# Down-weight jobs moved between stages and engines, and a new order of products in the output stage

## The diff under test

Jobs 0 to 5 move into the first stage: their raw block and signs get two buffers each in the space of the later sums t2 and t4 of the normalized tokens, and GpSimd makes their sums. The other 26 run with pairs 9 to 34, and their sums are made by VectorE, two after c21 of one pair and two after u2 of the next. The output stage takes its products in the order p1, p2, p3, p6, p5, p7, p4, with the loads of Wo, the partial sums and the finished blocks to match; its store buffers grow from four to eight. Three loads of attention blocks are issued a pair earlier, and the last group of the down stage takes its first two banks through three quarters of the sum before the fourth quarter. Cut to its core:

```diff
-J0 = 6
+NKV = 6
+J0 = 9
...
-PROD2 = ["p1", "p2", "p6", "p7", "p5", "p4", "p3"]
+PROD2 = [["p1", "p2", "p3", "p6", "p5", "p7", "p4"],
+         ["p1", "p2", "p6", "p7", "p5", "p4", "p3"]]
...
-EMIT = dict(p2=0, p5=1, p4=2, p3=3)
-SUMS = dict(p6=0, p7=1, p5=2)
+EMIT = [dict(p2=0, p5=1, p7=2, p4=3), dict(p2=0, p5=1, p4=2, p3=3)]
+LOWER = [("p7", "p4"), ("p5", "p4")]
+RIGHT = [("p5", "p7"), ("p5", "p3")]
+SUMS = [dict(p3=0, p6=1, p5=2, p7=3), dict(p6=0, p7=1, p5=2)]
 KT = [1, 4]
+LAST = [(b, kt) for b in range(2) for kt in range(3)] + [(0, 3), (1, 3)] + [
+    (b, kt) for b in range(2, 8) for kt in range(4)]
...
+        def job_raw(k, half):
+            slab, kb0 = (r0, 64 + 8 * (k % 2)) if k < NKV else (r1, 42)
+            return part(slab, kb0 + 4 * half, 4 * KB, BF16)
+
+        def job_sign(k, kb0, n):
+            slab, base = (r0, 96 + 8 * (k % 2)) if k < NKV else (r1, 50)
+            return part(slab, base + kb0, n * KB, FP8)
+
+        def jf(k, name):
+            return job_sign(k, JFPOS[name], 1)
...
-        s_st = [part(r1, 85 + i, KB, BF16) for i in range(4)]
+        s_st = [part(r1, 81 + i, KB, BF16) for i in range(8)]
         wo_b = [part(r0, 16 * i, 16 * KB, BF16) for i in range(6)]
-        wd = [part(r0, k, 8 * KB, FP8) for k in (0, 8, 16, 24, 32, 40, 64, 72)]
+        wd = [part(r0, k, 8 * KB, FP8) for k in (0, 8, 64, 72, 32, 40, 16, 24)]
...
+        def job_of(g):
+            return g - J0 + NKV if J0 <= g < J0 + NJ - NKV else None
...
-                        for b in range(8):
-                            bank_free(stage, pi, tq, b)
-                            for kt in range(n_kt):
-                                if b == 0:
-                                    e.wait_ge(h_in[(h0 + kt) % 4], 16 * ((h0 + kt) // 4 + 1))
-                                w = second_operand(stage, pi, tq, kt)
-                                mm = bank_product(b, h0 + kt, w, kt == 0, kt == n_kt - 1)
-                            mm.then_inc(mm2_s, 1)
+                        for b, kt in LAST:
+                            if kt == 0:
+                                bank_free(stage, pi, tq, b)
+                            if b == 0:
+                                e.wait_ge(h_in[(h0 + kt) % 4], 16 * ((h0 + kt) // 4 + 1))
+                            w = second_operand(stage, pi, tq, kt)
+                            mm = bank_product(b, h0 + kt, w, kt == 0, kt == n_kt - 1)
+                            if kt == n_kt - 1:
+                                mm.then_inc(mm2_s, 1)
...
+                if k == 2:
+                    e.wait_ge(jsg_s, 2 * NKV)
+                elif k == 3:
+                    for i in range(2):
+                        e.wait_ge(j_out[i], 16 * (NKV // 2))
...
+            def job_sum(k, i):
+                if i == 0:
+                    e.wait_ge(jsg_s, 2 * (k + 1))
+                else:
+                    e.wait_ge(jt_s, 4 * k + i)
+                out, one, two = [("t1", "b12", "b11"), ("t2", "b22", "t1"),
+                                 ("t4", "b21", "t2"), ("t3", "b22", "b12")][i]
+                e.tensor_tensor(jf(k, out), jf(k, one), jf(k, two), ALU.subtract,
+                                saturate=False).then_inc(jt_s, 1)
...
+                if job_of(g - 2) is not None:
+                    job_sum(job_of(g - 2), 2)
+                    job_sum(job_of(g - 2), 3)
...
                 c21(g)
+                if job_of(g - 1) is not None:
+                    job_sum(job_of(g - 1), 0)
+                    job_sum(job_of(g - 1), 1)
                 if g < NQ:
                     attn_mult(g, 1)
                 c12(g)
...
+            def emit_s(p, pos, bank, acc):
+                n = EMIT[0][p] * 16 + pos
+                k = n % 8
+                if n >= 8:
+                    e.wait_ge(s_out[k], 16 * (n // 8))
+                e.tensor_tensor(s_st[k], bank, acc, ALU.add).then_inc(se_s, 1)
...
+            for pi, p in enumerate(PROD2[0]):
+                for pos in range(16):
+                    if p == "p1":
+                        continue
+                    tq, b = pos // 8, pos % 8
+                    bank = BK[b]
+                    e.wait_ge(mm2_s, 8 * group(0, pi, tq) + b + 1)
+                    if p == "p2":
+                        e.wait_ge(eva_s, pos + 1)
+                        if pos == 0:
+                            e.wait_ge(rel_s, 4 * NU)
+                            e.wait_ge(a11_out[0], 16 * (NPAIR // 2))
+                            e.wait_ge(a11_out[1], 16 * (NPAIR // 2))
+                        emit_s(p, pos, bank, acc1[pos])
+                    elif p == "p3":
+                        if pos == 0:
+                            e.wait_ge(j_out[0], 16 * (NJ // 2))
+                            e.wait_ge(j_out[1], 16 * (NJ // 2))
+                        e.tensor_tensor(acc3[pos], bank, acc1[pos], ALU.add).then_inc(evd_s, 1)
+                    elif p == "p6":
+                        e.wait_ge(evd_s, sums_before(0, "p3", 0) + pos + 1)
+                        e.tensor_tensor(acc3[pos], bank, acc3[pos], ALU.add)
+                        e.tensor_tensor(acc1[pos], bank, acc1[pos], ALU.add).then_inc(evd_s, 1)
+                    elif p == "p5":
+                        e.wait_ge(evd_s, sums_before(0, "p6", 0) + pos + 1)
+                        emit_s(p, pos, bank, acc3[pos])
+                        e.wait_ge(se_s, EMIT[0]["p5"] * 16 + pos + 1)
+                        e.tensor_tensor(acc3[pos], bank, acc1[pos], ALU.add).then_inc(evd_s, 1)
+                    elif p == "p7":
+                        e.wait_ge(evd_s, sums_before(0, "p5", 0) + pos + 1)
+                        emit_s(p, pos, bank, acc3[pos])
+                        e.tensor_tensor(acc1[pos], bank, acc1[pos], ALU.add).then_inc(evd_s, 1)
+                    else:
+                        e.wait_ge(evd_s, sums_before(0, "p7", 0) + pos + 1)
+                        emit_s(p, pos, bank, acc1[pos])
+                    if b >= 4:
+                        if p == "p2" and tq == 1:
+                            wo_sum(b - 4)
+                        elif p == "p3":
+                            wo_sum(4 * tq + b)
+                        elif p == "p6" and tq == 0:
+                            wo_sum(8 + b)
...
+            def sign_job(k, half):
+                if half == 0:
+                    e.wait_ge(j_in[k % 2], 32 * (k // 2 + 1))
+                    if k >= NKV:
+                        e.wait_ge(j_out[(k - 1) % 2], 16 * ((k - 1) // 2 + 1))
+                    elif k >= 2:
+                        e.wait_ge(j_out[k % 2], 16 * (k // 2))
+                e.activation(job_sign(k, 2 * half, 2), job_raw(k, half), AF.Sign,
+                             saturate=False).then_inc(jsg_s, 1)
...
+                if 2 <= st < 2 + 2 * NKV:
+                    sign_job((st - 2) // 2, st % 2)
...
-                if J0 + 1 <= g <= J0 + NJ:
-                    sign_job(g - 1 - J0)
+                if job_of(g - 1) is not None:
+                    sign_job(job_of(g - 1), 0)
+                    sign_job(job_of(g - 1), 1)
...
             def load_job(k):
-                if k == 0:
+                if k < NKV:
+                    e.wait_ge(xn_s, 3 + 2 * k)
+                    if k >= 2:
+                        e.wait_ge(jsg_s, 2 * (k - 1))
+                elif k == NKV:
                     e.wait_ge(vps_s, NSUB)
                 else:
                     e.wait_ge(jsg_s, 2 * k)
                 for half in range(2):
                     cols = slice(half * 2048, (half + 1) * 2048)
-                    e.dma_start(jraw[:, cols], dn_pre[k, :, cols]).then_inc(j_in, 16)
+                    e.dma_start(job_raw(k, half), dn_pre[k, :, cols]).then_inc(j_in[k % 2], 16)
...
+            for k in range(NKV):
+                load_job(k)
+                if k >= 1:
+                    for i in range(4):
+                        job_sum(k - 1, i)
+            for i in range(4):
+                job_sum(NKV - 1, i)
...
-                if J0 + 2 <= g <= J0 + NJ + 1:
-                    job_sum(g - 2 - J0, 3)
-                if J0 <= g < J0 + NJ:
-                    load_job(g - J0)
-                if J0 + 1 <= g <= J0 + NJ:
-                    job_sum(g - 1 - J0, 0)
-                    job_sum(g - 1 - J0, 1)
-                    job_sum(g - 1 - J0, 2)
+                if job_of(g) is not None:
+                    load_job(job_of(g))
...
-            for i, blk in enumerate((0, 1, 2, 3)):
-                if i == 0:
-                    e.wait_ge(p_s["p1"], NPAIR)
-                elif i == 1:
-                    e.wait_ge(p_s["p3"], NPAIR)
-                else:
-                    e.wait_ge(mm2_s, 8 * (i - 1))
+            for blk in (0, 1, 3, 2):
+                if blk == 2:
+                    e.wait_ge(mm2_s, 8)
+                else:
+                    e.wait_ge(p_s[{0: "p1", 1: "p2", 3: "p3"}[blk]], NPAIR)
                 for k in range(4):
```

(196 more changed lines are left out.)

## What the kernel has to compute

```python
xn = layernorm(x)                                     # x: 4 x 4096 x 2048
q, k, v = xn @ Wq.T + bq, xn @ Wk.T + bk, xn @ Wv.T + bv
sq, sk = elu(q) + 1, elu(k) + 1                       # 16 heads of q, 4 of k and v
kv, k_sum = sk.T @ v, sk.sum(tokens)                  # for each head of k and v
s = (sq @ kv / (sq @ k_sum + 1e-6)) @ Wo.T
h = relu((xn @ sign(up).T) * up_scale)                # 8192 wide
g = silu((h @ sign(dn).T) * down_scale * output_scale)
y = x + s * g
```

## Where the time went without the edit

| | before |
|---|---|
| time, median of 3 runs | 2346.38 us (2344.58 to 2347.37) |
| profiled execution, its own time | 2344.15 us |
| span of its slowest core | 2342.6 us |
| spans of the 8 cores | 2330.1 to 2342.6 us |
| TensorE (PE) busy | 2250.6 us, 96% |
| VectorE (DVE) busy | 1114.4 us, 48% |
| ScalarE (ACT) busy | 711.4 us, 30% |
| GpSimd (POOL) busy | 502.1 us, 21% |
| granted TensorE clock of the slowest core | 0.986 of full speed |

### One profiled run, no edit

How to read it: one execution, slowest core, us unless ns; L and a number is a source line. 1 busy time by engine, 2 the same in 40 slices (tenths; PEclk the granted TensorE clock), 3 DMA queues, 4 the chain that set the end, 5 groups by cost and what they waited for, 6 DMA issues and landing times.

```text
span 2342.6 us, 29685 instructions; the slowest of 8 cores (2330.1 to 2342.6 us)
## 1 busy us (share of the span) xinstructions
PE 2250.6 (96%) x10880; PEld 1033.0 (44%) x10880; DVE 1114.4 (48%) x1363; ACT 711.4 (30%) x691; POOL 502.1 (21%) x495
## 2 busy tenths in 40 slices
PE   4999999998999999999999878999999999999998
PEld 2555544443344444444444333444444444444443
DVE  3779867766555555555555316520033011244443
ACT  2333345564455555555555310000010000011010
POOL 0000000003344443534444200000023000034333
PEclk7999999999999999999999999999999999999999
DMA  8444414457898888888888793383347232457553
GB/s 207 126 130 136 96 32 100 102 121 148 194 205 203 203 194 219 186 206 200 194 213 200 170 206 106 133 271 112 131 170 222 91 147 86 159 168 254 174 191 101
DMA packets 173326, 381.04 MB, mean 163 GB/s; under 512 B 11776, under 2 KB 120320, under 8 KB 156416
## 3 DMA queue, kind: packets, MB, share of 16 engines
q1 hardware_dynamic: 130720, 247.49, 30.9%
q0 software_dynamic: 32528, 114.31, 28.5%
q10 hardware_dynamic: 9936, 17.35, 2.1%
HBM read 339.26 MB, written 127.93 MB: 199 GB/s over the span
## 4 chain that ended last, share of the span: by engine, by line
PE 86%; DMA 7%; DVE 3%; issue 2%; ACT 1%; POOL 1%; DVEq 0%; POOLq 0%; SPq 0%; ACTq 0%
PE psB L417 15%; PE psC L417 11%; PE psA L472 10%; PE psB L472 10%; PE psA L417 10%; PE psC L472 10%; PE psM L472 5%; PE psN L472 5%; PE ps_k L331 5%; PE ps_v L341 5%; DMA r<-aS 2%; DMA hS<-r 2%; DMA r<-wv_cm 1%; PE ps_tr L300 1%; DMA sS<-r 1%
## 5 line engine op out<-in xcount | busy, mean ns | idle before, releaser
L417 PE MATMUL psB<-r 128*128 128x512 bf16 x1920 | 442.9, 382 | 7.2 <-DVE r L640 4.8
L417 PE MATMUL psC<-r 128*128 128x512 bf16 x1280 | 291.9, 379 | 2.4 <-DVE r L648 2.4
L417 PEld LDWEIGHTS psB<-r 128*128 128x128 bf16 x1920 | 188.7, 98 | 237.4 <-issue 15.8
L417 PE MATMUL psA<-r 128*128 128x512 bf16 x1280 | 291.9, 379 | 0.0
L472 PE MATMUL psA<-r 128*128 128x512 fp8e4 (+1 forms) x1120 | 260.3, 387 | 29.2 <-DMA r<-aS 19.4
L472 PE MATMUL psB<-r 128*128 128x512 fp8e4 (+1 forms) x1120 | 252.7, 379 | 0.0
L472 PE MATMUL psC<-r 128*128 128x512 fp8e4 (+1 forms) x1120 | 252.7, 379 | 0.0
L999 ACT ACTIVATE r<-r,os_bc 128x512 f32<-128x512 f32 x64 | 46.1, 722 | 578.5 <-DVE r L787 578.5
L1113 POOL TENSOR_TENSOR r<-r 128x512 f32<-128x512 f32 x64 | 81.3, 1271 | 584.7 <-DVE r L764 580.6
L417 PEld LDWEIGHTS psC<-r 128*128 128x128 bf16 x1280 | 124.9, 98 | 152.2 <-issue 3.3
L417 PEld LDWEIGHTS psA<-r 128*128 128x128 bf16 x1280 | 125.0, 98 | 149.7
(11 more groups left out here) (117 smaller groups left out, 2372.4 us busy)
## 6 DMA issues: line engine op xcount, KB each, us to landing
r<-hS SPq DMA_DIRECT2D x56, 1024.0 KB, 4.8
r<-dn_pre POOLq DMA_DIRECT2D x64, 512.0 KB, 8.0
r<-up_pre POOLq DMA_DIRECT2D x64, 512.0 KB, 8.5
hS<-r SPq DMA_DIRECT2D x32, 1024.0 KB, 11.4
wS<-r SPq DMA_DIRECT2D x32, 896.0 KB, 9.1
r<-wS SPq DMA_DIRECT2D x28, 1024.0 KB, 7.1
r<-x_own SPq DMA_DIRECT2D x16, 1024.0 KB, 6.0
r<-x_oth SPq DMA_DIRECT2D x16, 1024.0 KB, 5.5
```

The lines of the kernel that those rows point to most:

```text
L417: mm = e.matmul(CHAIN[p][:, j * 512:(j + 1) * 512], w[:, c * 128:(c + 1) * 128], x[:, c * 1024 + j * 512:c * 1024 + (j + 1) * 512], start= ...
```

## Expected

TensorE was taken to bound the kernel, so only waits and the clock behind them could be won back. The terms 9 + 20 + 4 - 3 = 30 us gave 2317 us, range 2302 to 2344.

## Measured

The kernel now needs 0.57% more time.

The change made the kernel slower: 2357.86 us (median, 2356.62 to 2362.81) against 2345.48 us before (2343.18 to 2347.37), a ratio of 1.0057 with a 95% interval of 1.004 to 1.0075. The forecast was 2317 us, with 2302 to 2344 as its range. In some executions of any of these kernels the cores of one die (four of the eight) show a lower clock and the time is some per cent longer; the kernels' times here are medians of the other executions.

What follows compares the result with a forecast made beforehand.

Steps and rivals of the forecast that it cites:

- six jobs in the first stage: First stage: ScalarE signs for 1.9 us a time between the exponentials, so the jobs may cost about 3 us.
- strongest rival: Up stage: store, next sign and work behind it take 2 us over a pair's 24.2; 52 us, 2368 us; slower 0.18.
- Gain at the turn from attention to up: Between attention and up: with the first job there at pair 9, loads, signs and stores leave it; 9 us won.
- Gain at the turn to the output stage and at the end: Earlier attention-block loads and eight store buffers win about 20 us with the clock; other matmuls before the last group win 4.

## Looking back

### Why the prediction was wrong

**The main cause: six jobs in the first stage were priced at 3 us and cost 50.4.** This is the step that failed: the forecast put the wait of a job's sign for an earlier job's store at nothing. It counted that ScalarE "signs for 1.9 us a time between the exponentials", which is right (1.91 us). It did not follow what a sign waits for. Two sign buffers serve six jobs, so the sign of job k + 2 needs the store of job k to have landed, and that store was issued only behind an x load that the normalization just ahead of the sign lets go. On the slowest core ScalarE stood 54.4 us in four waits, VectorE 48.4 us behind it, and the first stage grew from 301.5 to 351.9 us. With the same stores issued two token blocks earlier and nothing else altered, ScalarE waited 5.0 us, the first stage took 302.0 us and the kernel 2310.9 us, faster than before by 1.6% (1.1 to 2.2). The forecast had named this very ring as its strongest rival (job, store, next job's sign, all behind it), but looked for it in the up stage alone.

The Trainium skill, in the part "Architectural detail" of "TensorE: Matmul & The Clock Gate", calls ScalarE's queue strictly first in, first out; the trace agrees: nothing ran on ScalarE between 115.5 and 129.05 us, though VectorE had written the next exponential's input by 119.75.

**The ring in the up stage: it was there, and it did not bind.** The forecast's way to a slower end was that load, sign, sums and store of a job, now that VectorE makes the sums, take 2 us longer than a pair: 52 us for 26 jobs. ScalarE did wait for stores there, 60.5 us in 25 waits, but TensorE lost nothing: the pairs took 1000.8 us, 24.4 less than before. One reason may be that the median store landed in 4.8 us by the profile page of the changed kernel, where the forecast used the 9.1 of the kernel before; no run tests it.

**Gain at the turn from attention to up: forecast 9 us, measured 24.4 to 24.7 in all the pairs.** 10.2 of these came from a step that the forecast overlooked: VectorE multiplies the seventh attention product before it makes a square, and so frees TensorE's value bank earlier. With the store two blocks earlier and that swap undone the pairs took 1010.7 us instead of 1000.5, and the kernel 2322.6 instead of 2310.9 us. The other 14 us or so are the jobs' own absence from those pairs, which the term did mean: with the swap kept and all 32 jobs run with the pairs these took 1014.9 us, 14.4 more. The term was 5 us too small.

**Gain at the turn to the output stage and at the end: forecast 20 and 4 us, measured 13 to 15.** The gap before the output stage fell by 5.7 us, and the stages behind it by 7 to 9. The waits that the forecast summed (19.4 us for attention blocks, 6.1 for a store buffer, 3.7 for the last hidden block) did vanish, though by the timelines the three loads of attention blocks go out not a pair earlier each but some 18, 12 and 43 us, counted from the end of the pairs. But with the loads there sooner TensorE came sooner to the next hindrance: ScalarE's copies of the first product (L1059) go where the last pair's hidden sums lie until they are stored, and TensorE waited 17.5 us for that. Two lines of the timeline of the kernel with the earlier store show it (the bracket is the idle time ahead and what ended it):

```profile
1357.88 1.07 ACT L1059 COPY r<-psA 128x512 f32<-128x512 f32 x2 [30.61 <-DMA hS<-r]
...
1358.61 6.50 PE L487 MATMUL psA<-r 128*128 128x512 bf16 x16 [18.20 <-ACT r L1059]
```

The 16 matmuls took 6.50 us, against 3.62 in the rows around it: behind the wait the clock was at 0.50. With all 32 jobs run with the pairs and the rest of the change in place, the same wait was 26.0 us, in two parts, and only 2.7 us were won from the turn on: most of the gain there came only when six jobs left the pairs, and not from the order of products or the buffers alone.

**In sum:** the other terms were forecast at 33 us and came to 39 (24.4 + 5.7 + 9.2); the one term of -3 us came to -50.4 and turned the sign. That 39 lies so near 33 is in part luck: 10.2 us of it came from the swap, which the forecast had not seen. Without it the terms gave 29: 14 where 9 was forecast, and 15 where 24 was.

### What to carry to other kernels

Where work is slipped between the steps of an engine that others depend on, price its waits before its duration: for every buffer it reuses, find the instruction that frees it, the queue in which that one stands, and what must happen before it is issued. Here one line in another engine's program, two loop turns too late, turned a gain of some 1.6% into a loss of 0.6%. And when one wait is removed, look for the next that ends just behind it in the same stage before the whole of the first is booked as won.

### What the runs showed of the hardware

**A clock level between 0.50 and 1.00.** Six of eight cores had a granted clock of 0.81 in the first execution of the changed kernel, by the clock records from about 55 to 214 us, when they also fell to 0.50 at each wait; cores 4 and 5 had 1.00 there between waits. It was neither in a second profiled execution of the same kernel nor in that of any other kernel here, though with the stores issued earlier all engines worked harder in that stage. What brought it is open; it did not set the first stage's length, which was 351.9 us with it and 348.2 without. The Trainium skill, "TensorE: Matmul & The Clock Gate", Part 1, states a third level of 81.2% that a peak-current limiter sets for a whole die. The level agrees; that it takes the whole die does not, as cores 4 and 5 kept 1.00 beside cores 6 and 7 of their die.

**VectorE stood behind GpSimd's sums.** The first hidden sum of a pair (L620 before and L641 after: bf16, same shape and operands) from 690 to 1270 us, before, with GpSimd summing jobs, and after (duration ns: min, median, max):

```profile
L620 DVE TENSOR_TENSOR r<-r x24: 692/2278/3360, 703.6 to 1259.5; 128x1024 bf16<-128x1024 bf16 x24
```

```profile
L641 DVE TENSOR_TENSOR r<-r x24: 691/691/693, 692.7 to 1248.7; 128x1024 bf16<-128x1024 bf16 x24
```

By the timelines of the kernel before, a GpSimd sum ran beside 22 of the 24; the two without one took 692 and 693 ns. One of GpSimd's sums took 2.0 us, the same sum on VectorE 1.22 us. In that stretch the sums are 118.4 us of VectorE's work, but its busy time rose only from 317.28 to 384.11 us, as it was no longer held. The Trainium skill, "SBUF — State Buffer", "SBUF: two separate sides", says that a VectorE operation with two SBUF inputs and a GpSimd operation that reads SBUF exclude each other for a whole instruction; the trace agrees, with 1.6 us more in the median.
